# Three dense mixture-of-experts FFNs: the down product with tokens on the partitions of its result

### What does this kernel compute?

```python
# layers 1 and 2 (layer 2 in the form of its reference)
probs = softmax(t @ w_gate); tw, ti = top_k(probs, 2)
for e in range(8):
    we = sum(where(ti == e, tw, 0.0), axis=-1)
    h = gelu(t @ w1[e] + b1[e]) @ w2[e] + b2[e]      # 128 -> 512 -> 128
    out = out + we[:, None] * h
# layer 3
g = einsum('nd,edf->nef', xf, gate_w) + gate_b       # 128 -> 256
u = einsum('nd,edf->nef', xf, up_w) + up_b
h = silu(g) * u
expert_out = einsum('nef,efd->ned', h, down_w) + down_b
y = einsum('ne,ned->nd', probs, expert_out)
```

### Which lines change?

In the three dense FFNs the down product is turned round: a block of 128 tokens of the hidden halves is the loaded operand and the 128 columns of the down weights are streamed, so that a result [128 tokens, 128 columns] comes out. A step's three matmuls of 512 columns become twelve of 128, each with its own weight load. With tokens on the partitions a routing weight is one scalar for each partition, and one operation on 128 x 128 weighs a block and adds it to the running sums (four in place of one `weigh` and one `accumulate`). The spreading of the routing weights is gone: in its place 16 matmuls of 128 columns multiply the transposed weights with the rows of the second bias (loaded by a DMA, split into halves), which start the sums. At the end of an FFN, eight transposes on TensorE bring the sums back, and VectorE adds them to the residual from PSUM. One of ten activations that wrote the high half on ScalarE goes to VectorE as a copy (`HIGH_ON_ACT`), and ScalarE's copy of the down bias is dropped.

```diff
 GATHERS = 8
-AHEAD, AHEAD_OF = 4, ("wtd", "acc", "up", "act", "hid", "down", "prod", "high")
+AHEAD, AHEAD_OF = 4, ("wtd", "up", "act", "hid", "down", "prod", "high")
 TABLE_STEP = 1
...
-HIGH_ON_ACT = (0, 2, 4, 5, 7, 8, 10, 12, 13, 15)
+HIGH_ON_ACT = (0, 2, 4, 6, 8, 10, 12, 14, 15)
...
         steps, n = ffn_steps(st), 1 if cond else EXPERTS // 2
-        wide = 8 if cond else 2 * EXPERTS
+        wide = 8 if cond else 4
         second = 0 if cond else n
         outs = 0 if cond else 2 * EXPERTS
-        sums = max(outs - 1, 0)
-        return dict(logits=1, lg_sb=1, ex=1, w16=1, wT=1, wTsb=1, spread=wide, spread_sb=wide, split=1,
+        return dict(logits=1, lg_sb=1, ex=1, w16=1, wT=1, wTsb=1, spread=wide, spread_sb=wide if cond else 2, split=1,
+                    b2=0 if cond else 16, b2_hi=int(not cond), b2_lo=int(not cond),
                     w_dma0=16 * n, w_dma1=16 * second, w_hi0=2 * n, w_hi1=2 * second, w_split0=2 * n,
                     w_split1=2 * second,
-                    gate=steps if cond or gated else 0, up=steps, act=steps, hid=steps, down=steps, wtd=outs, acc=sums,
+                    gate=steps if cond or gated else 0, up=steps, act=steps, hid=steps, down=steps, wtd=outs,
                     rep=1 if cond else 0, weighed=steps - 2 if cond else 0,
...
+        b2_rows32 = tok[:, 0, :]
+        b2_hi = tok[:, 1, 0:64].bitcast(F16)
+        b2_lo = tok[:, 1, 64:128].bitcast(F16)
+        w_token = tok[:, 2, 0:64].rearrange("p (t e) -> p t e", e=EXPERTS)
+        sums = nxt[:, :].rearrange("p (t d) -> p t d", d=P)
         relT = oT[0:16, 0:TOK]
...
                     load_first(st)
+                ready(sp, st)
+                sp.dma_start(b2_rows32, dram[f"{st}_b2"]).then_inc(s["b2"], 16)
                 with sp.Fori(1, EXPERTS // 2) as i:
...
-                def up(i, k, between=lambda: None):
+                def up(i, k):
                     slot, half, c = k // (2 * C), (k // C) % 2, k % C
...
                             .then_inc(s["gate" if gated and u == 0 else "up"], 1)
-                        if u < len(banks) - 1:
-                            between()
...
                     w0 = slot * 1024 + (n_up * C + c) * P
-                    mm3(psum[:, 4 + half, :], (w_hi[:, w0:w0 + P], w_lo[:, w0:w0 + P]),
-                        (h_hi[:, j % RING, :], h_lo[:, j % RING, :]), c == 0, c == C - 1).then_inc(s["down"], 1)
+                    for t in range(4):
+                        out = psum[:, 4 + half, t * P:(t + 1) * P]
+                        hi, lo = (h[:, j % RING, t * P:(t + 1) * P] for h in (h_hi, h_lo))
+                        mm(out, hi, w_hi[:, w0:w0 + P], start=c == 0 and t == 0, stop=False)
+                        mm(out, hi, w_lo[:, w0:w0 + P], start=False, stop=False)
+                        last = mm(out, lo, w_hi[:, w0:w0 + P], start=False,
+                                  stop=c == C - 1 and t == 3)
+                    last.then_inc(s["down"], 1)
+                def bias_sums():
+                    pe.wait_ge(*s.at("wTsb", 1))
+                    pe.wait_ge(*s.at("b2_lo", 1))
+                    for t in range(TILES):
+                        out = psum[:, 6 + t // 4, (t % 4) * P:(t % 4 + 1) * P]
+                        mm(out, wT_full[:, t * P:(t + 1) * P], b2_hi, start=True, stop=False)
+                        last = mm(out, wT_full[:, t * P:(t + 1) * P], b2_lo, start=False, stop=True)
+                        if t % 4 == 3:
+                            last.then_inc(s["spread"], 1)
+                def turn_sums():
+                    for t in range(TILES):
+                        if t % 4 == 0:
+                            pe.wait_ge(*s.at("wtd", 2 * EXPERTS - 1 + t // 4))
+                        last = pe.transpose(psum[:, 6 + t // 4, (t % 4) * P:(t % 4 + 1) * P], sums[:, t, :], ident)
+                        if t % 4 == 3:
+                            last.then_inc(s["spread"], 1)
...
                 for k in range(per):
-                    first = at["pieces"] * (k - at["spread"])
-                    pieces = iter(range(max(first, 0), min(max(first + at["pieces"], 0), 2 * EXPERTS)))
-                    def piece():
-                        for n in pieces:
-                            spread(st, n, 1)
-                            break
-                    up(0, k, piece)
+                    up(0, k)
                     if k == at["transpose"]:
                         transpose_weights(st)
-                    piece()
+                    if k == at["spread"]:
+                        bias_sums()
                     if k >= LAG:
                         down(0, k - LAG)
-                    piece()
                 with pe.Fori(1, EXPERTS // 2) as i:
...
                     down(EXPERTS // 2 - 1, j)
+                turn_sums()
...
                 at = interleave(st)
-                wide = big[:, :].rearrange("p (e t) -> p e t", e=8)
                 links = 0 if gated else per - len(HIGH_ON_ACT)
-                acc = DST[st]
...
-                def accumulate(i, y):
-                    half = y % 2
-                    dve.wait_ge(*s.at("wtd", 4 * i + y + 1))
-                    dve.wait_ge(*s.at("acc", 4 * i + y - 1))
-                    a = acc[:, half * HALF:(half + 1) * HALF]
-                    tt(a, a, wtd[:, half, :], ALU.add).then_inc(s["acc"], 1)
...
                     dve.wait_ge(*s.at("down", per * i + C * (y + 1)))
-                    dve.wait_ge(*s.at("acc", 4 * i + y - 1))
-                    w = wide[:, bass.ds(2 * i + slot, 1), half * HALF:(half + 1) * HALF].rearrange("p a t -> p (a t)")
-                    stt(wtd[:, half, :], psum[:, 4 + half, :], w_bias[:, slot * 12:slot * 12 + 1], w,
-                        ALU.add, ALU.mult).then_inc(s["wtd"], 1)
+                    dve.wait_ge(*s.at("wtd", 4 * i + y - 1))
+                    for t in range(4):
+                        a = sums[:, 4 * half + t, :]
+                        last = stt(a, psum[:, 4 + half, t * P:(t + 1) * P],
+                                   w_token[:, 4 * half + t, bass.ds(2 * i + slot, 1)], a, ALU.mult, ALU.add)
+                    last.then_inc(s["wtd"], 1)
...
                         if first:
-                            dve.wait_ge(*s.at("spread_sb", y + 1))
+                            dve.wait_ge(*s.at("spread_sb", min(y, 1) + 1))
                         weigh(i, y)
...
                         weigh(i - 1, y)
-                    y = weighed_at(kind, k - 1)
-                    if y is not None:
-                        accumulate(i, y)
-                    y = weighed_at(kind, per + k - 1)
-                    if y is not None and not first:
-                        accumulate(i - 1, y)
                     for slot, part, nxt in lows_at(kind, k, first, last):
...
                 low_half(0, "down", 0)
-                dve.memset(acc[:, :], 0.0)
+                dve.wait_ge(*s.at("b2_hi", 1))
+                stt(b2_lo, b2_rows32, WSCALE, b2_hi, ALU.mult, ALU.subtract).then_inc(s["b2_lo"], 1)
                 router_top(st)
...
                 router_weights(st)
+                chain.done(ts(w_token, r8(9), 1.0 / WSCALE, None, ALU.mult))
                 for k in range(per):
                     step(0, k, first=True)
-                dve.wait_ge(*s.at("spread_sb", 2 * EXPERTS))
                 base = chain.n
...
                 for k in range(per, per + WEIGH):
-                    if weighed_at(kind, k) is not None and weighed_at(kind, k) < 3:
+                    if weighed_at(kind, k) is not None:
                         weigh(last_pair, weighed_at(kind, k))
-                    if weighed_at(kind, k - 1) is not None and weighed_at(kind, k - 1) < 3:
-                        accumulate(last_pair, weighed_at(kind, k - 1))
-                if st == "ffn2":
-                    chain.step(tt(resid[:, :], resid[:, :], keep[:, :], ALU.add))
-                dve.wait_ge(*s.at("acc", 4 * last_pair + 2))
-                chain.done(tt(resid[:, hi], resid[:, hi], acc[:, hi], ALU.add))
-                dve.wait_ge(*s.at("acc", 2 * EXPERTS - 1))
-                tt(resid[:, lo], resid[:, lo], acc[:, lo], ALU.add).then_inc(res["out"], 1)
-                weigh(last_pair, 3)
-                dve.wait_ge(*s.at("wtd", 2 * EXPERTS))
-                chain.wait()
-                tt(resid[:, hi], resid[:, hi], wtd[:, 1, :], ALU.add).then_inc(res["out"], 1)
+                    if k == per and st == "ffn2":
+                        chain.step(tt(resid[:, :], resid[:, :], keep[:, :], ALU.add))
+                for half, cols in enumerate((lo, hi)):
+                    dve.wait_ge(*s.at("spread", 3 + half))
+                    tt(resid[:, cols], resid[:, cols], psum[:, 6 + half, :], ALU.add).then_inc(res["out"], 1)
...
                                       ACT.Copy))
-                else:
-                    chain.done(fn(w_bias[:, bias:bias + 1], w_stage[:, base + n:base + n + 1], ACT.Copy, scale=WSCALE))
```

(17 more changed lines are left out.)

### What does the profiler show before the change?

How to read it: one execution, slowest core, us unless ns; L and a number is a source line. 1 busy time by engine, 2 the same in 40 slices (tenths; PEclk the granted TensorE clock), 3 DMA queues, 4 the chain that set the end, 5 groups by cost and what they waited for, 6 DMA issues and landing times. The chain is left out here.

```text
span 710.5 us, 10244 instructions
## 1 busy us (share of the span) xinstructions
PE 601.3 (85%) x2996; PEld 325.9 (46%) x2996; DVE 518.3 (73%) x1136; ACT 461.3 (65%) x860; POOL 156.6 (22%) x156
## 2 busy tenths in 40 slices
PE   4966794899988999979899877778999978688995
PEld 3424573567443444434574456643444453233332
DVE  3797654846066799984983268576899978777998
ACT  5645463358748999847468455348999835358763
POOL 2250767635100000055153302100000023300000
PEclk9995797899987999999899999989999969779999
DMA  8602121000020010100000000000010110000110
GB/s 332 225 1 89 46 47 53 1 0 1 1 94 30 31 60 30 60 0 1 0 1 1 0 1 0 1 30 31 31 60 30 56 46 0 0 23 23 50 40 30
DMA packets 10492, 27.67 MB, mean 39 GB/s; under 512 B 1888, under 2 KB 4192, under 8 KB 10192
## 3 DMA queue, kind: packets, MB, share of 16 engines
q1 hardware_dynamic: 9344, 24.02, 9.9%
q0 software_dynamic: 960, 1.97, 1.1%
q10 hardware_dynamic: 144, 1.15, 0.4%
HBM read 25.04 MB, written 2.10 MB: 38 GB/s over the span
## 5 line engine op out<-in xcount | busy, mean ns | idle before, releaser
L700 PE MATMUL psum<-in_hi,w_hi 128*128 128x512 f16 x264 | 105.5, 399 | 13.0 <-DVE h L1403 6.1
L701 PE MATMUL psum<-in_lo,w_hi 128*128 128x512 f16 x264 | 105.1, 398 | 0.0
L702 PE MATMUL psum<-in_hi,w_lo 128*128 128x512 f16 x264 | 104.5, 396 | 0.0
L1287 DVE TENSOR_TENSOR h_lo<-h,h_hi 128x512 f16<-128x512 f32 x128 | 86.9, 688 | 12.3 <-ACT h L1856 10.6
L1856 ACT ACTIVATE h<-psum,w_bias 128x512 f32<-128x512 f32 x128 | 87.1, 685 | 2.0 <-PE psum L702 1.6
L700 PE MATMUL psum<-h_hi,w_hi 128*128 128x512 f16 x180 | 70.4, 391 | 9.3 <-DVE h_lo L1410 7.7
L701 PE MATMUL psum<-h_lo,w_hi 128*128 128x512 f16 x180 | 70.3, 390 | 0.0
L702 PE MATMUL psum<-h_hi,w_lo 128*128 128x512 f16 x180 | 70.1, 389 | 0.0
L1854 ACT ACTIVATE h_hi<-psum,w_bias 128x512 f16<-128x512 f32 x80 | 55.2, 689 | 13.5 <-PE psum L702 11.7
L700 PEld LDWEIGHTS psum<-in_hi,w_hi 128*128 128x128 f16 x264 | 26.7, 101 | 51.4 <-issue 14.9
L1976 ACT ACTIVATE oT<-psum,small 64x512 f32<-64x512 f32 x64 | 43.5, 680 | 3.0 <-PE psum L957 1.7
(11 more groups left out here) (266 smaller groups left out, 1341.1 us busy)
## 6 DMA issues: line engine op xcount, KB each, us to landing
w_stage<-in_ffn_w SPq DMA_DIRECT2D x16, 514.5 KB, 3.4
w_stage<-in_ffn_w SPq DMA_DIRECT2D x8, 386.5 KB, 3.0
q<-in_ffn_w SPq DMA_DIRECT2D x6, 512.0 KB, 13.0
w_stage<-in_cond_w SPq DMA_DIRECT2D x2, 960.0 KB, 6.5
att_w<-in_att_w SPq DMA_DIRECT2D x1, 1120.0 KB, 11.2
att_w<-in_att_w ACTq DMA_DIRECT2D x1, 1120.0 KB, 5.2
vbd<-in_ffn_w SPq DMA_DIRECT2D x2, 512.0 KB, 15.7
small<-in_small SPq DMA_DIRECT2D x1, 578.0 KB, 3.5
```

The source lines that it names most:

```text
L700: mm(out, w[0], x[0], start=start, stop=False)
L701: mm(out, w[0], x[1], start=False, stop=False)
L702: return mm(out, w[1], x[0], start=False, stop=stop)
L1287: tt(h_lo[:, r, :], h32[:, r, :], h_hi[:, r, :], ALU.subtract).then_inc(s["hid"], 1)
```

### How long did it take before?

| what | before |
|---|---|
| time, median of 3 runs | 710.84 us (708.81 to 711.4) |
| profiled execution, its own time / span | 712.36 us / 710.5 us |
| TensorE (PE) matmul busy | 601.3 us, 85% of the span, 2996 matmuls |
| TensorE weight load (PEld) busy | 325.9 us, 46%, 2996 loads |
| VectorE (DVE) busy | 518.3 us, 73% |
| ScalarE (ACT) busy | 461.3 us, 65% |
| GpSimd (POOL) busy | 156.6 us, 22% |
| mean granted TensorE clock of the span | 0.917 of full speed |

### Faster or slower?

The kernel now needs 2.5% less time.

The changed kernel takes 692.18 us (median; 690.13 to 693.92) against 709.83 us for the kernel before, measured beside it: a ratio of 0.9749, with a 95% interval of 0.9713 to 0.9785. The profiled execution took 693.92 us with a span of 692.0 us, against 712.36 and 710.5 us.

The account below looks back on a forecast made before the run. Layers 1 and 2's FFNs were taken as bound by TensorE, layer 3's by VectorE. Terms of -2 us from layers 1 and 2 and -6 us from layer 3 gave 703 us, range 692 to 717.

Parts of the forecast that it names:

- TensorE's sum: Each dense FFN: dropping 16 spreading matmuls takes away 3.4 us of TensorE time; the bias matmuls give back 0.9 us.
- ScalarE's copies: First pairs of layers 1 and 2: ScalarE makes 2 copies instead of 16, easing them by perhaps 1 us each.
- the shorter first pair: Layer 3: with the spreading gone from its short first pair, the forecast goes from 4.8 to 6 us less.
- TensorE's part of layers 1 and 2: Layers 1 and 2 by TensorE: short matmuls and last transposes against dropped spreading, said to come out about even.
- the price of the short matmuls: Down product: twelve short matmuls take 0.67 to 0.69 us a step against 0.64, adding 2 to 3 us per layer 1 and 2.
- The strongest way to a slower end: Steady loop: three short matmuls take 0.25 us, a down product 1.0 us, total about 744 us; slower given 0.16.
- weighing on VectorE: Layer 3: weighing and adding falls from 1433 ns to 1.13 us per result, 4.8 us less over 16 results.
- Turning the sums back: End of each dense FFN: the last transposes lie open and cost about 1 us, an estimate.

### Why the time fell by more than twice what was forecast

**The main cause.** The dense FFNs became faster because the spreading of the routing weights left their first pairs, and not because of the turned down product. With only the spreading taken out of the kernel before, 710.7 us became 694.84 us, 15.9 of the 17.8 us that the whole change brings beside the same runs; with the spreading put back into the changed kernel it took 705.0 us, 12.1 us more. The traces put it at the same place: the first pairs of experts of the three FFNs, where the spreading stood (from the cast of the input to the fourth weighing), sum to 120.05 us before and 101.74 us after, and all that follows in these FFNs to 170.1 and 169.9 us.

**The step that failed: the first pair was mis-sized.** The forecast took the spreading out of TensorE's sum (3.4 us off, 0.9 us of bias matmuls back, in each FFN) and gave 1 us to ScalarE's copies, 3.5 us for each of layers 1 and 2, and in layer 3 it left 1.2 us for the shorter first pair: 8.2 us in all. The first pairs won 7.3, 4.3 and 6.7 us, 18.3 in all, and the 10 us between are what the forecast was short by. (By an estimate from the granted clocks about 3 of the 18.3 us at most can be TensorE's clock in these two executions and not the change.) The forecast priced the first pair by a window of the steady part, where TensorE is full and ScalarE has slack. In the first pair of the kernel before, ScalarE was the limit while the copies lasted: in layer 1 it ran almost without a pause from 220.4 to 243.9 us, the eight steps in which it also made two copies of 0.475 us took 2.1 us each on average against 1.3 us in the steady part, and VectorE waited 9.6 us for its activations. So taking the copies away shortened these steps until TensorE was the next limit. The profile before held the number that would have told it: in the window from 220 to 240 us ScalarE was busy 19.50 of 20 us and TensorE made 82 matmuls instead of 94. The Trainium skill's page Perfetto Trace Analysis, in its section Optimizing Scalar/DVE Operations, puts ScalarE's overhead for an operation from PSUM at about 51 ns, half of what the profiled duration suggests since the rest overlaps the next one. The trace shows the overlap, since a copy recorded as 613 ns on average keeps ScalarE for 0.475 us; the 51 ns by themselves no run here shows.

**A sum that did not close.** The forecast called TensorE's part of layers 1 and 2 even. Its own terms, 2 to 3 us more for the short matmuls and 1 us for the transposes against 2.5 us less, add up to 0.5 to 1.5 us more in each. That would have put the forecast higher, and further off.

**How the spreading cost.** It was a matmul on TensorE and a copy on ScalarE for each piece, and either engine alone can hold a first pair. With the copies alone put back the changed kernel took 702.2 us, 9.3 more; with the matmuls alone 700.1 us, 7.2 more; with both 705.0, 12.1 more. So taking only one of the two away would have left part of the cost standing.

**Right: the price of the short matmuls.** Twelve with a load each were forecast at 0.67 to 0.69 us for a step, from the first three of a burst in the routed FFN; they take 0.67 us, 0.056 each, and 0.02 us more than three long ones. The strongest way to a slower end, 0.25 us for three of them as later in that burst, did not come. The Trainium skill's page TensorE: Matmul & The Clock Gate gives, in its section Back-to-back issue gap, 81 ns as the sustained distance of matmuls of 128 columns with a load each; the measured 56 ns decides against it here, and is the page's other figure, for a single matmul's gap.

**Right in kind, too large: weighing on VectorE.** Layer 3 was to win 4.8 us over its 16 results, from 1433 ns becoming 1.13 us in each. Behind its first pair it won 1.6 us. The forecast took 283 ns from another operation of 128 columns, where the new one is recorded at 342, and it added recorded durations, which overlap. By starts, weighing kept VectorE for 0.66 us and the add for 0.61, and the four operations that replace them take 1.03, so that 0.24 us are saved and not 0.30. VectorE's timeline in layer 1, before and after, shows these distances:

```profile
248.27 0.74 DVE L1311 SCALAR_TENSOR_TENSOR gate_wtd<-psum,w_bias,big 128x512 f32<-128x512 f32 x1
248.93 0.68 DVE L1269 SCALAR_TENSOR_TENSOR w_lo<-w_stage,w_hi 128x512 f16<-128x512 f32 x1
...
250.13 0.69 DVE L1278 TENSOR_TENSOR nxt<-nxt,gate_wtd 128x512 f32<-128x512 f32 x1
250.74 0.69 DVE L1287 TENSOR_TENSOR h_lo<-h,h_hi 128x512 f16<-128x512 f32 x1
```

```profile
250.86 1.12 DVE L1328 SCALAR_TENSOR_TENSOR nxt<-psum,tok,nxt 128x128 f32<-128x128 f32 x4
251.89 0.68 DVE L1293 SCALAR_TENSOR_TENSOR w_lo<-w_stage,w_hi 128x512 f16<-128x512 f32 x1
```

Nor is that won in full: a steady pair of layer 3, with four results, became 0.4 us shorter (17.26 to 16.86 us) and not about 1.0. VectorE, which had no wait in such a pair before, now stands twice in it for ScalarE's activation:

```profile
645.29 0.75 DVE L1312 SCALAR_TENSOR_TENSOR h<-psum,w_bias,gate_wtd 128x512 f32<-128x512 f32 x1 [0.29 <-ACT gate_wtd L1858]
...
653.73 0.75 DVE L1312 SCALAR_TENSOR_TENSOR h<-psum,w_bias,gate_wtd 128x512 f32<-128x512 f32 x1 [0.31 <-ACT gate_wtd L1858]
```

**The end: priced about right, and made up for.** Turning the sums back was put at 1 us in each FFN. From the last weighing to the last add it takes 2.55, 2.56 and 2.57 us where it took 1.47: two groups of four transposes and two adds from PSUM stand in a row behind the last weighing. But in the kernel before an accumulation and two adds to the residual stood ahead of its last weighing and are gone from there. From the twelfth weighing to the last add the three FFNs took 19.10, 20.36 and 13.82 us before and take 18.92, 20.17 and 13.06 us now, so that the end as a whole costs nothing.

**What the turned product is worth here.** By itself little that shows: 0.36 us more in a steady pair of layers 1 and 2, 0.4 us less in one of layer 3, and 0.2, 0.2 and 0.8 us less from the twelfth weighing to the end. It pays because it makes the spreading needless. What stays open is the split of the last 2 us between the changed kernel (692.9 us) and the kernel before without spreading (694.8 us), whose intervals overlap. The dropped memset of the sums, by which the transposed weights are copied 0.7 us sooner in each FFN, 2.1 us in all, would account for it; no run isolated it.

### What carries over to other kernels?

Price what a change takes out in the stretch where it stood, and not in the steady state: one-time work that is interleaved into a loop's first pass can hold that pass on an engine that has slack later, and then it costs more than the steady state tells. Read which engine runs without a pause in that stretch, and take an operation's cost from the distance of the starts and not from its recorded duration. And when a change has two parts, ask what the simpler one alone would bring: leaving out the spreading would show nearly the whole gain here, and where tokens already lie on partitions somewhere, a scalar for each partition needs no spreading.

### What did the runs show of the hardware that was not expected?

Layer 2's first pair won only 4.3 us where layer 1's won 7.3, and in this trace the clock seems to have taken part: TensorE, busy 2.65 of 4 us in the first of these windows of the kernel after, was granted 1.2 GHz (0.50) in the second and came back to 2.4 GHz (1.00) only at about 480 us.

```profile
468.00:472.00 4.00, 2.65 (x9) 0.71 (x7) 3.70 (x35) 2.41 (x5) 0.00 (x0) 0.60 0.42 132
472.00:476.00 4.00, 2.50 (x14) 1.49 (x15) 3.79 (x12) 2.94 (x7) 0.00 (x0) 0.50 0.00 0
476.00:480.00 4.00, 4.00 (x40) 3.17 (x38) 2.23 (x5) 2.13 (x4) 0.00 (x0) 0.62 0.00 0
480.00:484.00 4.00, 4.00 (x50) 2.94 (x48) 1.95 (x4) 3.53 (x7) 0.00 (x0) 1.00 0.02 4
```

In the kernel before, that pair had a mean clock of 0.92, and 0.86 after. In layer 1 it went the other way. Here are the first 14 us of its first pair, before and after: the clock was 0.51 before and 0.78 after, and before it was back at 1.00 only at about 221 us, when 11 matmuls of 512 columns in a row had started 0.43 us apart, 2.3 us more than at the upper level.

```profile
207.21:221.21 14.00, 11.23 (x38) 5.00 (x38) 11.99 (x49) 8.28 (x15) 0.00 (x0) 0.51 0.12 38
206.73:220.73 14.00, 12.47 (x96) 7.88 (x96) 12.53 (x53) 11.10 (x20) 0.00 (x0) 0.78 0.14 42
```

So a part of the 7.3 us of layer 1 is likely the clock of these two executions. With ScalarE's copies put back layer 2's first pair reached its first weighing 19.11 us after the cast, sooner than the 20.26 us of the changed kernel, which has less to do; its clock was 0.95. No run isolated this, and differences of a few microseconds between the first pairs of single traces are not read as causes here. The main cause does not hang on it: the medians of several executions moved with the spreading, by 15.9 us where it was taken out and 12.1 us where it was put back.
